# Expert products of a routed feed-forward layer: weights as the stationary operand, tiles of 256 tokens

**Profiler page.** One profiled execution on the slowest core, in us unless ns is written; L12 is line 12 of the kernel. 1 busy time (PEld: TensorE's weight loads), 2 busy tenths in 40 slices (PEclk: granted clock), 3 DMA queues, 4 the chain that ended last, 5 costly groups with the idle time before them and its releaser, 6 DMA issues. The chain is left out here.

```text
span 1969.4 us, 35153 instructions
## 1 busy us (share of the span) xinstructions
PE 1762.6 (90%) x10549; PEld 1056.5 (54%) x10550; DVE 1269.6 (64%) x2059; ACT 928.8 (47%) x1480; POOL 1497.5 (76%) x904
## 2 busy tenths in 40 slices
PE   6669999999999999999999999999999958888840
PEld 6535555555555555555555555555555447777730
DVE  6665666666666666666666666666667236666658
ACT  4314554455445445544554444455445425555544
POOL 2148997898889879978997898789878935666643
PEclk9659999999999999999999999999999979999975
DMA  9110000000000000000000000000000023333346
GB/s 270 37 41 7 9 9 12 20 9 6 15 20 11 13 16 11 9 12 19 10 7 13 20 10 15 5 20 9 2 12 1 1 61 112 112 112 112 108 119 185
DMA packets 119907, 78.37 MB, mean 40 GB/s; under 512 B 10954, under 2 KB 113762, under 8 KB 119538
## 3 DMA queue, kind: packets, MB, share of 16 engines
q1 hardware_dynamic: 99760, 50.87, 9.4%
q0 software_dynamic: 8704, 17.91, 2.7%
q10 hardware_dynamic: 11332, 7.97, 1.3%
HBM read 44.37 MB, written 32.09 MB: 39 GB/s over the span
## 5 line engine op out<-in xcount | busy, mean ns | idle before, releaser
L714 POOL TENSOR_TENSOR psum<-psum,probs 128x1024 f32<-128x1024 f32 x384 | 913.1, 2378 | 135.3 <-ACT probs L756 114.2
L813 DVE TENSOR_REDUCE mx<-mxb 128x2 f32<-128x1024 f32 x512 | 622.8, 1216 | 475.0 <-PE mxb L926 474.9
L756 ACT ACTIVATE probs<-st 128x1024 f32<-128x1024 f32 x512 | 500.2, 1023 | 342.3 <-PE st L978 333.0
L992 PE MATMUL ov<-probs,V 128*64 128x512 f32 x2048 | 496.3, 605 | 2.9 <-ACT o_raw L763 2.9
L854 DVE RECIPROCAL rsum<-rsum 128x128 f32<-128x128 f32 x256 | 239.1, 938 | 41.6 <-ACT rsum L769 41.6
L926 PE MATMUL mxb<-kh,qh 64*128 64x512 f32 x1024 | 235.3, 455 | 22.0 <-DVE mx L813 18.0
L992 PEld LDWEIGHTS ov<-probs,V 128*64 128x64 f32 x2048 | 124.4, 136 | 240.5 <-issue 215.5
L976 PE MATMUL st<-qh,kh 64*128 64x512 f32 x1024 | 207.4, 400 | 23.6 <-DVE mrow L825 23.6
L1206 POOL DMA_INDIRECT y_scratch<-ys,xs x136 | 132.5, 974 | 123.2 <-DVE ys L1366 98.0
L976 PE MATMUL st<-qh,kl 64*128 64x512 f32 x1024 | 202.8, 391 | 0.0
L978 PE MATMUL st<-mT,ones_k 64*128 64x512 f32 x1024 | 202.3, 390 | 0.0
(11 more groups left out here) (214 smaller groups left out, 2364.9 us busy)
## 6 DMA issues: line engine op xcount, KB each, us to landing
xs<-slot_scratch SPq DMA_DIRECT2D x136, 64.5 KB, 1.8
r<-y_scratch SPq DMA_DIRECT2D x32, 256.0 KB, 3.3
xin<-in_L_attn_x SPq DMA_DIRECT2D x8, 512.0 KB, 5.1
xn_scratch<-xnorm ACTq DMA_DIRECT2D x8, 512.0 KB, 5.7
xb<-xn_scratch SPq DMA_DIRECT2D x8, 512.0 KB, 4.1
att_scratch<-y SPq DMA_DIRECT2D x8, 512.0 KB, 3.2
yq<-att_scratch SPq DMA_DIRECT2D x16, 256.0 KB, 3.0
xnq<-xn_scratch SPq DMA_DIRECT2D x16, 256.0 KB, 3.4
```

What stands on the lines that cost most here:

```text
L714: nc.gpsimd.tensor_tensor(psum8[:, u % 2, :], a0, probs[:, (8 * u + kt) % NP, :], ALU.add).then_inc(acc_done, 1)
L756: nc.scalar.activation(probs[:, s % NP, :], st[:, s % 2, :, :], ACT.Exp, scale=SCALE).then_inc(exp_done, 1)
L813: nc.vector.tensor_reduce(mx[:, :, m // 2, m % 2], mxb[:, :, :], AX.X, ALU.max).then_inc(mx_free, 1)
L992: last = pe.matmul(ov[head(j), :], V[:, kt, c0:c0 + DH], probs[:, s % NP, half(j)], start=(kt == 0), stop=(kt == NKT - 1))
```

**Old kernel.**

- median of 3 runs: 1971.28 us (1969.21 to 1971.61)
- profiled execution, its own time: 1971.34 us
- span in the profile: 1969.4 us
- mean granted TensorE clock: 0.956
- busy over the span: PE 1762.6, VectorE 1269.6, ScalarE 928.8, GpSimd 1497.5 us
- 60 to 80 us (end of the first stage): PE 11.95, VectorE 18.76 of 20 us
- weight split on VectorE in the first stage: 5.5 us in 8 instructions
- memset of the bias tile at the entry to the experts stage, GpSimd: 3.5 us
- 1900 to 1970 us (last stage): PE 0, VectorE 53.21 of 70 us, DMA 0.64

**Reference program.**

```python
xn = layernorm(x)                                  # x: 8 x 1024 x 128
s = attention(xn)                                  # 8 heads of 64, out-projection, layernorm, (y + xn) / sqrt(2)
# _moe over xn: 8192 tokens, H = 128, DFF = 256, E = 8 experts, K = 2 of them per token
gout = xt @ Wg.T
topv, topi = jax.lax.top_k(gout, K)
w = jax.nn.softmax(topv, axis=-1)
g = jnp.einsum('th,efh->etf', xt, W1) + b1[:, None, :]
v = jnp.einsum('th,efh->etf', xt, W2) + b2[:, None, :]
h = jax.nn.silu(g) * v
eo = jnp.einsum('etf,ehf->eth', h, W3) + b3[:, None, :]
out = jnp.einsum('eth,te->th', eo, comb)           # comb: the two weights w, put at the chosen experts
x + s * silu(out)
```

**Change tried.** The experts stage takes 72 tiles of 256 slots, each in two halves of 128 rows. The up products have the weights as stationary operand and 256 tokens as moving operand, in plain float32, so g and v come out with features on partitions, ready to be the stationary operand of the down product; the transposes of h and their copies are gone. ScalarE copies the current expert's weights into one of two fixed buffers for each tile. The biases are per-partition operands: of the tanh on ScalarE (b1/2) and of the VectorE passes on g and v. The addition of 1 to the tanh becomes a pass of ScalarE, and the factor 0.5 of the SiLU goes into W3. In the first stage the split of the expert weights and the bias scratch are left out, and the biases are loaded transposed. Padding rows are 256 for each expert, in 16 scatters without a wait between them, where there were 8 with one. The residual is prepared 8 token tiles at a time instead of 4.

```diff
     NE, F = b1.shape
-    NTILE = 2 * NT + NE
+    TT = 2 * P
+    NTILE = NT + NE
     assert NE == 8 and F == 2 * P and NT * NE == HALF
...
-        w12_hi = sb("w12_hi", [P, NE, 2 * F], F32R)
-        w12_lo = sb("w12_lo", [P, NE, 2 * F], F32R)
+        w12 = sb("w12", [P, NE, 2 * F])
...
-                sp.dma_start(b12_raw[:, 0:F], b1).then_inc(rows_in, 16)
-                sp.dma_start(b12_raw[:, F:2 * F], b2).then_inc(rows_in, 16)
+                with nc.allow_non_contiguous_dma("biases, once"):
+                    for g in range(2):
+                        sp.dma_start(b1T[:, g, :], b1.rearrange("e (g p) -> g p e", p=P)[g]).then_inc(rows_in, 16)
+                        sp.dma_start(b2T[:, g, :], b2.rearrange("e (g p) -> g p e", p=P)[g]).then_inc(rows_in, 16)
...
-                    nc.scalar.activation(w12_hi[:, e, :], wps[:, e % 2, :], ACT.Copy).then_inc(wt_hid, 1)
+                    nc.scalar.activation(w12[:, e, :], wps[:, e % 2, :], ACT.Copy).then_inc(wt_free, 1)
                     act.wait_ge(w3_done, e + 1)
-                    nc.scalar.activation(w3T_a[:, e, :, :], w3ps[:, 0:F], ACT.Copy).then_inc(w3_free, 1)
+                    nc.scalar.activation(w3T_a[:, e, :, :], w3ps[:, 0:F], ACT.Copy, scale=0.5).then_inc(w3_free, 1)
...
-                    if steps[0] % 2 == 0 and steps[0] // 2 <= NE:
-                        split_expert(steps[0] // 2 - 1)
-
-                def split_expert(e):
-
-                    dve.wait_ge(wt_hid, e + 1)
-                    nc.vector.tensor_tensor(w12_lo[:, e, :], wps[:, e % 2, :], w12_hi[:, e, :].bitcast(F32),
-                                            ALU.subtract).then_inc(wt_free, 1)
 
...
-                for e in range(NE):
-                    nc.gpsimd.iota(pad_rows[:, D:ROW].bitcast(U32), [[1, 1]], base=DUMMY + e * P,
-                                   channel_multiplier=1).then_inc(pad_ids, 1)
-                    pool.wait_ge(pad_ids, e + 1)
-                    pool.indirect_dma_start(slot_dram[:, :], bass.IndirectOffsetOnAxis(pad_slots[:, e:e + 1], 0),
-                                            pad_rows[:, :], None).then_inc(pads_in, 16)
-                    pool.wait_ge(pads_in, 16 * e + 16)
+                pad_rows = oT[:, 1:NPAIR, :].rearrange("p a s -> p (a s)")[:, 0:2 * NE * ROW].rearrange("p (n r) -> p n r", r=ROW)
+                nc.gpsimd.memset(pad_rows[:, :, 0:D], 0.0).then_inc(pad_ids, 1)
+                nc.gpsimd.iota(pad_rows[:, :, D].bitcast(U32), [[P, 2 * NE]], base=DUMMY, channel_multiplier=1).then_inc(pad_ids, 1)
+                pool.wait_ge(pad_ids, 2)
+                for n in range(2 * NE):
+                    pool.indirect_dma_start(slot_dram[:, :], bass.IndirectOffsetOnAxis(pad_slots[:, n // NE, n % NE:n % NE + 1], 0),
+                                            pad_rows[:, n, :], None).then_inc(pads_in, 16)
+                pool.wait_ge(pads_in, 16 * 2 * NE)
 
...
-                xs = sb("xs", [P, RING, ROW], F32, c_)
-                xsT_hi = sb("xsT_hi", [P, 2, P], F32R, c_)
-                xsT_lo = sb("xsT_lo", [P, 2, P], F32R, c_)
-                th = sb("th", [P, 2, F], F32, c_)
-                gated = sb("gated", [P, 2, F], F32, c_)
-                h = sb("h", [P, 2, F], F32, c_)
-                hT = sb("hT", [P, 2, F], F32, c_)
-                ys = sb("ys", [P, RING, D], F32, c_)
+                xs = sb("xs", [P, RING, 2, ROW], F32, c_)
+                xsT = sb("xsT", [P, 2, TT], F32, c_)
+                w_now = sb("w_now", [P, 2, 2 * F], F32, c_)
+                th = sb("th", [P, 2, 2, TT], F32, c_)
+                th1 = sb("th1", [P, 2, 2, TT], F32, c_)
+                gated = sb("gated", [P, 2, 2, TT], F32, c_)
+                hT = sb("hT", [P, 2, 2, TT], F32, c_)
+                ys = sb("ys", [P, RING, 2, D], F32, c_)
                 xtp = ps("xtp", [P, 2, HALF], ctx=c_)
-                gv = ps("gv", [P, 2, 2 * F], ctx=c_)
-                hTp = ps("hTp", [P, 2, HALF], ctx=c_)
+                gp = ps("gp", [P, 2, 2, TT], ctx=c_)
+                vp = ps("vp", [P, 2, 2, TT], ctx=c_)
                 yp = ps("yp", [P, 2, HALF], ctx=c_)
...
+                def second_of(eng, J):
+
+                    cell = tile_expert[0:1, J:J + 1] if isinstance(J, int) else tile_expert[0:1, bass.ds(J, 1)]
+                    return (eng.value_load(cell, min_val=0, max_val=NE ** (GROUP + 2) - 1) >> 3) & (NE - 1)
+
...
                         pool.sem_inc(turns, 1)
-                        pool.indirect_dma_start(y_dram[:, :], bass.IndirectOffsetOnAxis(xs[:, k, D:ROW].bitcast(U32), 0),
-                                                ys[:, k, :], None).then_inc(ys_out[k], 16)
+                        for r in range(2):
+                            pool.indirect_dma_start(y_dram[:, :], bass.IndirectOffsetOnAxis(xs[:, k, r, D:ROW].bitcast(U32), 0),
+                                                    ys[:, k, r, :], None).then_inc(ys_out[k], 16)
...
-                    nc.gpsimd.memset(ones_r[:, :].bitcast(F32), 1.0).then_inc(c_set, 1)
-                    nc.gpsimd.memset(b12[:, :, :].bitcast(F32), 0.0).then_inc(c_set, 1)
-                    pool.wait_ge(c_set, 2)
...
                     def transpose_x(j, k):
                         pe.wait_ge(xs_in[k], (j - k) * (16 // RING) + 16)
                         if at_least(j, 2):
-                            pe.wait_ge(x_lo_done, j - 1)
-                        pe.transpose(xtp[:, k % 2, 0:P], xs[:, k, 0:D], ident[:, :]).then_inc(x_transposed, 1)
-
-                    def products(j, k, e):
-                        pe.wait_ge(x_lo_done, j + 1)
+                            pe.wait_ge(x_copied, j - 1)
+                        for r in range(2):
+                            last = pe.transpose(xtp[:, k % 2, r * P:(r + 1) * P], xs[:, k, r, 0:D], ident[:, :])
+                        last.then_inc(x_transposed, 1)
+
+                    def up(j, k):
+
+                        pe.wait_ge(x_copied, j + 1)
+                        pe.wait_ge(w_copied, j + 1)
                         if at_least(j, 2):
-                            pe.wait_ge(h_done, j - 1)
-                        o = gv[:, k % 2, :]
-                        pe.matmul(o, ones_r[:, :], b12[:, bass.ds(e, 1), :], start=True, stop=False)
-                        pe.matmul(o, xsT_hi[:, k % 2, :], w12_hi[:, bass.ds(e, 1), :], start=False, stop=False)
-                        pe.matmul(o, xsT_lo[:, k % 2, :], w12_hi[:, bass.ds(e, 1), :], start=False, stop=False)
-                        pe.matmul(o, xsT_hi[:, k % 2, :], w12_lo[:, bass.ds(e, 1), :], start=False, stop=True).then_inc(gv_done, 1)
-
-                    def transpose_h(j, k):
-                        pe.wait_ge(h_done, j + 1)
-                        if at_least(j, 2):
-                            pe.wait_ge(hT_copied, j - 1)
-                        for g in range(2):
-                            last = pe.transpose(hTp[:, k % 2, g * P:(g + 1) * P], h[:, k % 2, g * P:(g + 1) * P], ident[:, :])
-                        last.then_inc(hT_done, 1)
+                            pe.wait_ge(hT_done, j - 1)
+                        for o, first_f, sign in ((gp, 0, g_up), (vp, 2, v_up)):
+                            for f in range(2):
+                                cols = slice((first_f + f) * P, (first_f + f + 1) * P)
+                                last = pe.matmul(o[:, k % 2, f, :], w_now[:, k % 2, cols], xsT[:, k % 2, :], start=True, stop=True)
+                            last.then_inc(sign, 1)
 
                     def down(j, k, e):
-                        pe.wait_ge(hT_copied, j + 1)
+                        pe.wait_ge(hT_done, j + 1)
                         if at_least(j, 2):
                             pe.wait_ge(ys_ready, j - 1)
-                        for g in range(2):
-                            last = pe.matmul(yp[:, k % 2, 0:D], hT[:, k % 2, g * P:(g + 1) * P], w3T[:, bass.ds(e, 1), g, :],
-                                             start=(g == 0), stop=(g == 1))
+                        for r in range(2):
+                            for f in range(2):
+                                last = pe.matmul(yp[:, k % 2, r * D:(r + 1) * D], hT[:, k % 2, f, r * P:(r + 1) * P],
+                                                 w3T[:, bass.ds(e, 1), f, :], start=(f == 0), stop=(f == 1))
                         last.then_inc(down_done, 1)
 
                     transpose_x(0, 0)
                     transpose_x(1, 1)
-                    pe.wait_ge(b_in, 48)
-                    pe.wait_ge(c_set, 2)
+                    pe.wait_ge(b_in, 32)
                     experts_of(pe, 0, now)
-                    products(0, 0, now[0])
+                    up(0, 0)
 
                     def one(j, k):
                         if exists(j + 2):
@@ -1273,122 +1253,129 @@
                         if k == 0:
                             experts_of(pe, group_now[0], now)
                         if exists(j + 1):
```

(171 more changed lines are left out.)

45 lines of the change are left out of this document (15 added, 30 removed).

**After the run.** About level: a run takes 0.25% more time than it did.

The changed kernel takes 1975.22 us (median of 8 runs, 1974.39 to 1977.78) against 1971.44 us for the kernel before (8 runs, 1969.21 to 1974.11): a ratio of 1.0025, 95% interval 1.0015 to 1.0036. It is slightly slower, by about 4 us (well within 2%), where 1932 us was forecast. The profiled execution of the changed kernel is the slowest of its eight (1977.78 us), so the two profiles lie 6.6 us apart where the medians lie 3.8 us apart.

What follows compares the result with a forecast made beforehand. TensorE bounded the experts stage before; after, three engines near 3.0 us a tile were taken as 3.4 us, 245 us, gaining about 35 us. With 4 us net besides, 1971 - 39 = 1932 us, range 1908 to 1962.

Steps and rivals of the forecast that it cites:

- 3.4 us a tile: Experts stage: three engines end near 3.0 us a tile, overlap imperfect, so 3.4 us, 245 us in all, gaining about 35 us.
- TensorE's tile: Experts stage: up 1.75 us, down 0.9 and two transposes 0.25 make 2.9 us a tile of 256 tokens.
- The other engines: Experts stage, each tile of 256 tokens: ScalarE 2.75 us, GpSimd 2.9 us, VectorE 2.3 us.
- The rival in the prediction: Experts stage: each tile's chain overlaps little, 4.3 us a tile, 310 us, about 1997 us; chance of slower 0.09.
- The head of the kernel: Before the experts stage: weight split (5.5 us) leaves VectorE's serial routing chain; with the stage's entry, 4 us net gain.
- The entry: Entry to the experts stage: 3.5 us bias memset leaves, scattered bias load gives some back; part of 4 us net.

**Why the prediction was wrong.**

**The main cause.** TensorE's work on the changed tiles was as fast as forecast, and a wait that the forecast did not look for gave the gain back: once a group of 8 tiles VectorE's residual pass stands 7.4 us for GpSimd's beta pass, and TensorE then stops for 8 us. The change makes the residual's chunk twice as large (GpSimd's gamma and beta passes take 2.37 and 2.35 us instead of 1.3), and puts these passes behind tiles 5 and 6 of a group instead of 2 and 3, while VectorE still takes the result in the step of tile 7, right behind its output of the second-last tile. These lines of the change are not in the printed part of its diff:

```diff
-                        if k == 2:
+                        if k == 5:
                             pool.wait_ge(q_normed, J)
...
-                        if k == 3:
+                        if k == 6:
                             pool.wait_ge(q_affine, J * 2 - 1)
```

VectorE therefore waits 61.3 us in all: 7.0 to 7.4 us in seven groups, each followed by a TensorE stop of 7.7 to 8.0 us, and 10.0 us at the end of the stage. With the chunk handled a group earlier and VectorE's pass two tiles later, all work kept, the kernel took 1932.45 us instead of 1975.22, with 14.4 us of that wait left. In the kernel before, moving the two passes behind tiles 5 and 6 and nothing else made it 56 us slower, with a VectorE wait of 4.0 us in each of 16 groups. So the placement alone can do it. How much of the changed kernel's wait is due to the larger passes and how much to the placement wasn't run apart.

**The step that failed.** The prediction summed each engine's work for a tile of 256 tokens (TensorE 2.9, ScalarE 2.75, GpSimd 2.9, VectorE 2.3 us), spread the once-a-group work evenly over the tiles, and took 3.4 us a tile since the overlap would not be perfect, 245 us for the stage. Measured were 287.1 / 72 = 3.99 us. A sum spread over tiles has no place for a wait that comes once a group. The changed kernel's text showed it: VectorE's wait on the beta pass stands right after its output of a tile that GpSimd must scatter, twice, before it gets to the beta pass. That the kernel with the wait moved comes out at 1932.45 us and 246.0 us of scatters, next to the 1932 and 245 that were forecast, is luck: the 3.4 us named no cause, and in that run the time beyond TensorE's 2.84 us a tile includes 26.9 us of waits for tile loads, which the forecast did not have either.

**TensorE's tile: right.** The forecast took each further 256-column pass at 220 ns and summed 2.9 us a tile; the undisturbed tiles of the changed kernel start 2.84 us apart. At that rate TensorE alone would need 72 x 2.84 = 204 of the 287.1 us from first to last scatter. With GpSimd's two passes left out, they took 233.2 us.

**The other engines: somewhat low, and not what bound.** ScalarE's tanh with a per-partition bias took 466 ns for 256 columns where 382 to 385 were taken, so its tile is 0.38 (token copy) + 0.62 (weight copy) + 2 x 0.47 (tanh) + 0.63 (the +1) + 0.39 (normalisation) = 2.95 us where 2.75 was forecast. VectorE's passes with a per-partition operand took 479 instead of 420 ns, 2.5 us a tile instead of 2.3. GpSimd's scatters came 1.26 us apart back to back where 0.974 + 0.18 were taken, 3.05 us a tile with its passes instead of 2.9. GpSimd's sum was not what bound: leaving out 38 us of its work gained 11 us over the run that kept it and moved the wait, in which TensorE's waits for tile loads are 10.0 us longer.

**The rival in the prediction: wrong too.** It feared tiles of 4.3 us because each runs its chain with little overlap. The tiles do overlap, at 2.84 us; the loss is in seven stops of 8 us and a wait of 10 us at the end. That the kernel did end slower, as this rival said, came about another way.

**The head of the kernel: right in part.** Some 4 us were forecast from the weight split that leaves VectorE's routing chain and from a lighter entry to the experts stage. The first score product of attention starts at 90.3 instead of 97.3 us, and 4.2 us of that remain when the experts stage begins (first load at 1593.8 instead of 1598.0 us); that the weight split is the reason was not run alone, and where the other 2.8 us went is open. The entry gave nothing net. The first up product does come sooner after the first load, 9.5 instead of 12.6 us (1603.27 less 1593.78, 1610.57 less 1597.97). But from there to the first scatter it takes 13.4 instead of 8.3 us, so this scatter comes 22.9 us after the first load, before 20.9. Head and entry together gave 2.2 of the 4 us (4.2 - 2.0), and the last stage took 1.4 us more than before.

**The clock** made each stop dearer, as a follow-up cost. Around one stop the granted clock fell from 1.00 to 0.50, and four up passes took 2.04 instead of 1.03 us when TensorE started again after 8 us of idling. A group takes 33.1 us ((1900.1 - 1668.3) / 7, from residual pass to residual pass), where 8 x 2.84 + 7.4 + 1.2 (the pass itself) is 31.3; the slower restart is among what makes up the remaining 1.8. The Trainium skill, "TensorE: Matmul & The Clock Gate", section "What's actually happening", tells of these two levels, 1.2 GHz after idling and 2.4 GHz when busy; the trace agrees (0.50 and 1.00). It is a symptom here: with the wait moved, the clock is 0.90 to 0.97 in the middle of the stage, where the changed kernel has 0.80 to 0.93, with no other remedy.

VectorE cannot take the next tile's work past the waiting pass. The Trainium skill, "PSUM — Partial Sum Buffer", section "Engine vs sequencer instructions", calls the queues of ScalarE, VectorE and GpSimd strict first-in first-out; the trace agrees: during the 7.38 us the gate of the next tile had its input (ScalarE's +1 for it ended at 1730.70) and began at 1736.95.

What remains open is the 28.4 us of a group with the wait moved. TensorE's tiles alone need 8 x 2.84 = 22.8 us of it, GpSimd's scatters and passes 24.9. The trace names 26.9 us of TensorE waiting for tile loads, 8 times, as often as the three 512 KB chunk loads go into the same queue. In the one that ends at 1699.75 us the tile's load was not stuck behind them: it was issued late, at 1697.42 us, and landed 2.3 us later. Its buffer came free late, since the scatter that reads it took 6.2 us to land (2.5 in the median) while the chunk loads had the DMA engines busy at a share of 0.81. That the chunk loads slow the scatter is read from the overlap in time and was not tested.

**What to carry to other kernels.**

When work is done once in several tiles beside a software pipeline, don't spread it over the tiles: follow it through the engines' program order, and count what the producing engine must finish between the last thing the waiting engine gave it and the result that this engine waits for. Put the consumer at least one such latency behind the producer, in the next group if need be, with buffers to allow it. In the profile such a stop shows as a wait with few occurrences and a long maximum (here 7 to 10 times, 7 to 9 us), while every engine's busy share falls together.

**What the runs showed of the hardware.**

A 128x256 tanh on ScalarE took 466 ns in the changed kernel, with a per-partition bias, and 382 ns in the kernel before, without one; VectorE's 128x256 pass took 479 ns with a per-partition scalar operand, 420 ns with a constant. Indirect scatters issued back to back came 1.26 us apart; they landed after 2.5 us in the median, and one beside 1.5 MB of chunk loads after 6.2 us. Waiting for GpSimd cost more than GpSimd's work: moving the wait gained 43 us, leaving the work out as well another 11. And a stop of 4.0 us a group reached the end almost whole (groups 3.6 us further apart in the kernel before with the passes moved).
